# A two-layer graph kernel: a deeper gather ring, four look-up buffers, and another order of vector work in the third layer

### Which function is being tuned?

```python
def _L0_gnn_ref(x, edge_index, num_layers):
    src, dst = edge_index
    cnt = jax.ops.segment_sum(jnp.ones((edge_index.shape[1],), x.dtype), dst, num_segments=N)
    denom = jnp.maximum(cnt, 1.0)[:, None]
    final = x * 0.25
    for _ in range(3):
        summed = jax.ops.segment_sum(x[src], dst, num_segments=N)
        x = summed / denom
        final = final + x * 0.25
    return final
...
x = _layernorm(x + _L0_gnn_ref(x, edge_index, 3))          # x is 100000 x 32, 50000 edges sorted by dst
x = _layernorm(x + _L1_gnn_ref(x, edge_index, edge_attr_16, ...))  # MLPs on edges, then on nodes
```

### Which lines change?

It does three things. The first layer's ring has 65 chunks: the 16 new ones lie in the tiles `y_out`, `z` and `sq`, which nothing else uses before the third layer; GpSimd's wait for a free place is now on the chunk 65 back. The look-up rows have four buffers, the two new ones in the tile `x_in`, and a load waits for the buffer's use four loads back. In the loop over chunks the call of `adds(n - 1)` stands behind the blend and the norm passes, where it stood right behind `products(n)`. The amounts of gathered, multiplied and added data are the same.

```diff
--- before.py
+++ after.py
@@ -111,7 +111,9 @@
     WC = 8
     REACH = 11
     CTILES = NCH * CW
-    RING = NCH // 2
+    HALF = NCH // 2
+    SPARE_ROWS = 16
+    RING = HALF + SPARE_ROWS
     BITS = 16
     V = 6
     PACK = 512 // V
@@ -277,7 +279,8 @@
                 dst_hot = [carve([P, U, P], BF16, 2) for _ in range(HOTS)]
                 table_i, hi_i, lo_i = (carve([P, WORDS], I32) for _ in range(3))
                 table16 = [carve([P, WORDS], BF16, 2) for _ in range(2)]
-                src_rows = [carve([P, 2, CE], F16, 2) for _ in range(2)]
+                ROWS = 4
+                src_rows = [carve([P, 2, CE], F16, 2) for _ in range(ROWS - 2)]
                 off_lane, src_hot = [carve([P, CE], BF16, 2) for _ in range(2)], [carve([P, CE], BF16, 2) for _ in range(HOTS)]
                 lane_p = carve([P, 1])
                 lower, ones16, zeros16 = carve([P, P], BF16, 2), carve([P, P], BF16, 2), carve([P, P], BF16, 2)
@@ -293,7 +296,6 @@
                 packed = carve([P, CTILES, V])
                 assert taken[0] <= nat_words
 
-                ring = [tmp(f"ring{q}", [P, U, D]) for q in range(RING)]
                 into = tmp("into", [P, TILES, WB])
                 into_c = tmp("into_c", [P, CTILES, WC])
                 lane_at, lane_c_at = tmp("lane_at", [P, TILES]), tmp("lane_c_at", [P, CTILES])
@@ -305,6 +307,11 @@
                 late = [tmp(f"late{q}", [P, CW, D]) for q in range(LATE)]
                 x_in, x1_in, y_out = pair("x_in", [P, GB, D]), pair("x1_in", [P, GB, D]), pair("y_out", [P, GB, D])
                 z, sq = tmp("z", [P, GB, D]), tmp("sq", [P, GB, D])
+                src_rows += [t[:, :, :].rearrange("p b d -> p (b d)").bitcast(F16).rearrange("p (c e) -> p c e", c=2)
+                             for t in x_in]
+                ring = [tmp(f"ring{q}", [P, U, D]) for q in range(HALF)]
+                ring += [t[:, U * q:U * q + U, :] for t in (*y_out, z, sq) for q in range(GB // U)]
+                assert len(ring) == RING
                 avg, var, rs, inv = (tmp(n, [P, GB]) for n in ("avg", "var", "rs", "inv"))
 
                 def fsem(name):
@@ -326,7 +333,7 @@
                          "rel_row_ready", "rel_spread", "list_ready", "lanes_off"))
                 slot_ready = fsem("slot_ready")
                 kept = [fsem(f"kept{q}") for q in range(GATHERS)]
-                rows_in = [fsem(f"rows_in{h}") for h in range(2)]
+                rows_in = [fsem(f"rows_in{h}") for h in range(ROWS)]
                 gathered = [fsem(f"gathered{q}") for q in range(GATHERS)]
                 stored = [fsem(f"stored{j}") for j in range(STORES)]
                 x_read, y_stored = [fsem(f"x_read{h}") for h in range(2)], [fsem(f"y_stored{h}") for h in range(2)]
@@ -626,9 +633,9 @@
                         for c in range(NCH):
                             h = c % 2
                             if shared(c + 1):
-                                dve.wait_ge(rows_in[(c + 1) // 2 % 2], 16 * ((c + 1) // 4 + 1))
+                                dve.wait_ge(rows_in[(c + 1) // 2 % ROWS], 16 * ((c + 1) // 2 // ROWS + 1))
                                 hold(dve, looked, c + 2 - HOTS)
-                                v.tensor_scalar(src_hot[(c + 1) % HOTS], src_rows[(c + 1) // 2 % 2][:, (c + 1) % 2, :],
+                                v.tensor_scalar(src_hot[(c + 1) % HOTS], src_rows[(c + 1) // 2 % ROWS][:, (c + 1) % 2, :],
                                                 lane_p, None, ALU.is_equal).then_inc(src_hot_too, 1)
                             dve.wait_ge(looked, c + 1)
                             hold(dve, chosen_ready, c - 1)
@@ -781,8 +788,6 @@
                         for n in range(3 * NCH):
                             k, c = divmod(n, NCH)
                             products(n)
-                            if c:
-                                adds(n - 1)
                             if k == 1 and c >= 7 and c % 2:
                                 blend((c - 7) // 2)
                             if k == 2 and c < LAST_BLENDS:
@@ -794,6 +799,8 @@
                                     centre((c - 5) // 2)
                                 elif c >= 6:
                                     spread_of((c - 6) // 2)
+                            if c:
+                                adds(n - 1)
                             if c == NCH - 1:
                                 adds(n)
                         spread_of((NCH - 6) // 2)
@@ -921,13 +928,13 @@
 
                         saved = 0
                         for i in range(NCH // 2):
-                            hold(sp, off_ready, alone_under(2 * i - 2))
-                            hold(sp, src_hot_too, shared_under(2 * i - 2))
-                            sp.dma_start(src_rows[i % 2], lane_dram[2 * i:2 * i + 2, :].unsqueeze(0).broadcast_to(
-                                [P, 2, CE])).then_inc(rows_in[i % 2], 16)
+                            hold(sp, off_ready, alone_under(2 * i - 2 * ROWS + 2))
+                            hold(sp, src_hot_too, shared_under(2 * i - 2 * ROWS + 2))
+                            sp.dma_start(src_rows[i % ROWS], lane_dram[2 * i:2 * i + 2, :].unsqueeze(0).broadcast_to(
+                                [P, 2, CE])).then_inc(rows_in[i % ROWS], 16)
                         sp.wait_ge(place_ready, 2)
                         sp.dma_start(place_dram, place_nat).then_inc(ids_out, 16)
-                        while saved < RING:
+                        while saved < HALF:
                             keep(saved)
                             saved += 1
                         sp.wait_ge(slot_ready, 2)
@@ -1011,9 +1018,9 @@
                         for c in range(NCH):
                             if shared(c):
                                 continue
-                            act.wait_ge(rows_in[c // 2 % 2], 16 * (c // 4 + 1))
+                            act.wait_ge(rows_in[c // 2 % ROWS], 16 * (c // 2 // ROWS + 1))
                             hold(act, src_hot_ready, k - 1)
-                            nc.scalar.activation(off_lane[k % 2], src_rows[c // 2 % 2][:, c % 2, :], ACT.Square,
+                            nc.scalar.activation(off_lane[k % 2], src_rows[c // 2 % ROWS][:, c % 2, :], ACT.Square,
                                                  bias=neg_lane_no2, scale=2.0).then_inc(off_ready, 1)
                             act.wait_ge(off_ready, k + 1)
                             hold(act, looked, c - HOTS + 1)
```

### What did one profiled run look like?

One profiled execution on the slowest core, in us unless ns is written; L12 is line 12 of the kernel. 1 busy time (PEld: TensorE's weight loads), 2 busy tenths in 40 slices (PEclk: granted clock), 3 DMA queues, 4 the chain that ended last, 5 costly groups with the idle time before them and its releaser, 6 DMA issues. The chain is left out here.

```text
span 2622.7 us, 61835 instructions
## 1 busy us (share of the span) xinstructions
PE 1750.3 (67%) x18555; PEld 1200.2 (46%) x18555; DVE 2052.1 (78%) x6323; ACT 1213.1 (46%) x2923; POOL 1752.3 (67%) x1492
## 2 busy tenths in 40 slices
PE   0233447764666555555488798888888888848886
PEld 0222336653433333333256555555555555536664
DVE  3976988873666577777789888888889888828887
ACT  0867137762444344455444444444444444426664
POOL 5877427776777675554178888888888888853331
PEclk9999997765666555555589988888988888869998
DMA  1034204443898822222355555555555555537775
GB/s 41 14 92 110 71 26 139 122 130 95 204 209 202 198 68 82 82 83 86 103 97 99 97 97 91 95 97 93 91 98 96 90 93 96 87 80 198 193 192 127
DMA packets 550465, 286.06 MB, mean 109 GB/s; under 512 B 351728, under 2 KB 468312, under 8 KB 550336
## 3 DMA queue, kind: packets, MB, share of 16 engines
q1 hardware_dynamic: 351484, 236.05, 32.6%
q0 software_dynamic: 87808, 22.57, 11.9%
q10 hardware_dynamic: 111044, 26.04, 5.1%
HBM read 180.97 MB, written 103.48 MB: 108 GB/s over the span
## 5 line engine op out<-in xcount | busy, mean ns | idle before, releaser
L881 PE MATMUL bank<-spread,lanes 128*128 128x128 f32 (+1 forms) x1568 | 543.4, 508 | 352.4 <-ACT lanes L1040 171.8
L1704 POOL DMA_INDIRECT backward<-h_sums,h_put_src x392 | 635.4, 1621 | 138.6 <-issue 82.6
L881 PEld LDWEIGHTS bank<-spread,lanes 128*128 128x128 f32 x1568 | 364.0, 292 | 531.2 <-ACT lanes L1040 335.0
L422 POOL DMA_INDIRECT ring<-in_x_dram,src_get x392 | 405.1, 1034 | 213.1 <-issue 187.3
L739 DVE TENSOR_TENSOR node_sums<-node_sums,bank 128x128 f32 (+1 forms) x784 | 276.7, 353 | 158.9 <-PE bank L881 68.9
L439 POOL DMA_INDIRECT late<-means,get_c x196 | 194.7, 993 | 140.3 <-DVE spread L721 75.3
L1694 POOL DMA_INDIRECT h_y_src<-y_rows,get_c x196 | 210.8, 1076 | 105.3 <-issue 105.3
L1040 ACT ACTIVATE lanes<-off,one 128x256 f32<-128x256 f32 (+1 forms) x294 | 159.7, 543 | 255.4 <-PE bank L881 250.4
L439 POOL DMA_INDIRECT ring<-means,get_c x196 | 204.0, 1041 | 72.5 <-issue 59.5
L1966 PE MATMUL bank<-h_unpack,h_s_part 128*32 128x512 bf16 x588 | 207.1, 508 | 0.0
L1579 PE MATMUL bank<-h_hi,h_hot 128*128 128x32 bf16 x1568 | 131.0, 179 | 51.6 <-DVE node_sums L1587 51.4
(11 more groups left out here) (296 smaller groups left out, 5099.6 us busy)
## 6 DMA issues: line engine op xcount, KB each, us to landing
means<-node_sums SPq DMA_DIRECT2D x98, 256.0 KB, 2.4
backward<-zeros SPq DMA_DIRECT2D x98, 256.0 KB
h_y_win<-y_lanes SPq DMA_DIRECT2D x392, 64.0 KB
h_rows<-src_padded SPq DMA_DIRECT2D x98, 256.0 KB
node_sums<-lane_dram SPq DMA_DIRECT2D x49, 256.0 KB
x_in<-means SPq DMA_DIRECT2D x49, 256.0 KB
y_rows<-y_out SPq DMA_DIRECT2D x49, 256.0 KB, 2.2
y_lanes<-y_out SPq DMA_DIRECT2D x49, 256.0 KB, 2.9
```

Source lines behind the costliest of these rows:

```text
L422: pool.indirect_dma_start(ring[n % RING][:, u, :], None, x, bass.IndirectOffsetOnAxis(get[SRC][:, n, u:u + 1].bitcast(U32), 0)).then_inc(g ...
L881: ins = nc.tensor.matmul(bank[h][:, u * w:(u + 1) * w], lanes[h][:, u, :], spread[h][:, u * w:(u + 1) * w], start=True, stop=True)
L1704: pool.indirect_dma_start(backward[u // 2], bass.IndirectOffsetOnAxis(ix_put[m % 2][:, u:u + 1].bitcast(U32), 0), sums[m % 2][:, u, 0:D], ...
```

### How fast was the old version?

| | |
|---|---|
| time, median of 3 runs | 2626.62 us (2623.26 to 2628.64) |
| profiled execution, time | 2625.21 us |
| profiled execution, span | 2622.7 us |
| busy VectorE (DVE) | 2052.1 us, 78% |
| busy GpSimd (POOL) | 1752.3 us, 67% |
| busy TensorE (PE) | 1750.3 us, 67% |
| busy ScalarE (ACT) | 1213.1 us, 46% |
| granted TensorE clock, mean | 0.794 |

### What happened to the run time?

The kernel now needs 3.9% less time.

The kernel after takes 2523.73 us (median of 4 runs, 2521.53 to 2529.28), beside 2627.63 us for the kernel before in the same comparison: a ratio of 0.9605, 95% interval 0.9577 to 0.9633. The profiled execution has a span of 2519.3 us, 103.4 us less than before.

A forecast was written before the change was run, and what follows sets the result against it. Limits: ScalarE in the look-up, GpSimd's gathers then the consumers in the first layer, VectorE in the third. 2626.6 - 50 (list and ring) - 47 (third layer) gave about 2530 us; predicted 2532 us, range 2512 to 2568.

The forecast's parts named there:

- the three stretches: Look-up, first layer and third layer, each with its own limit; together 50 and 47 us were to go.
- Look-up: Making of the list: four buffers remove nearly all of 27 us of ScalarE's waits; list ready at about 347, not 372 us.
- First layer: With 65 places GpSimd never stops, gathers end at about 554 us; consumers set the end at about 573 us, was 625.
- the term "about 50 us" of list and ring together: Earlier list and ring of 65 places together: first layer ends at about 573 us instead of 625, about 50 us gained.
- Third layer: Norm passes first: a pair of chunks falls from 7.26 to about 6.2 us; 46 pairs give about 47 us.
- The second layer keeps its time: Second layer, bound by gathers: no change in time.
- The edge and node stages keep their times: Stages outside the three layers and the look-up; the prediction named the edge stages and claimed no change.
- The way to the other side: First layer slows to 3.4 us a chunk against 2.3, losing 108 us: about 2638 us; slower had chance 0.04.

### Why was the prediction right, and where it missed?

The forecast was 2532 us (2512 to 2568), and 2523.73 us was measured; the gain was put at 97 us and came to 103.9 us. Nearly all of it comes from the three stretches that the forecast named, but the terms were mis-sized and one stretch was thought not to move. That the total came so close is in part luck: the start and the first layer gave 61.5 us for a forecast of about 50, the third layer 35.9 for 47, and these two errors of 11 us cancel.

The main cause of the gain is that waits in the first layer and ahead of it went: ScalarE's for the look-up's rows of lanes (38.0 us), GpSimd's stand with a full ring (71.8 us at its longest), and with it VectorE's wait for late gathers at the layer's end. 61.5 of the 103.4 us by which the profiled span fell are there already when the second layer's first gather is issued (at 576.8 us, where it was 638.3). With only the order of the adds changed back, the kernel kept that gain and took 2563.86 us beside 2623.96 us of the kernel before. The third layer's order makes most of the rest: with the order undone the layer took 363.6 us, with it 327.1 us.

- *Look-up: the wait of about 27 us for rows of lanes goes, the list comes 25 us earlier.* Right in mechanism. Of the 38.0 us that ScalarE waited for rows nothing is left; 6.9 us of the 10.7 us at the start became a wait for TensorE. The look-up's last choice starts at 241.2 us instead of 273.4, and the first product at 340.8 us instead of 370.1, 29.3 us earlier. The stretch between the two grew from 96.7 to 99.6 us, as foreseen, because gathers now run beside it to the end: VectorE's 392 comparisons for the list took 80.2 us from first to last start instead of 77.4, and 81.1 us with the ring of 65 alone.
- *First layer: GpSimd never stops, the consumers set the end at about 573 us.* Right: the longest pause of GpSimd before the first product fell from 71.8 to 0.3 us, and the last add of the first layer ends at 572.3 us. That the end was met so closely is again luck: the products began some 9 us before the 350 us assumed, a chunk took 2.34 us rather than 2.3, and 4.4 us lay between the last product and the end of the last add. The size of the gain was wrong for another reason: the forecast, with 625 less 573 us, took 625 us as the end of the stretch before, which is when the last gather is issued (624.4 us); the last add ended at 633.9 us. So the term "about 50 us" of list and ring together measured 61.5 us. Each half alone was worth about as much: four row buffers alone took 2593.98 us, the ring of 65 alone 2596.93 us, beside 2623.96 us. The two gains, 31.4 and 28.8 us at the second layer's first gather, add up to 60.2 of the 61.5 us, since each shortens another limit: the list moves the start of the consumers, the ring takes the gathers out of their way.
- *Third layer: a pair of chunks, with the norm of one group, falls from 7.26 to about 6.2 us, 47 us in all.* This is the term that failed in size. The wait of 1.22 us behind the late matmul went, and came back as 1.37 us with the order undone. But the pair fell to 6.41 us only, and the layer gained 35.9 us. The forecast priced the newly exposed loads of the bases (offsets into `node_sums` that VectorE loads into registers ahead of its adds) at too little: 7.26 less 1.22 us leaves 6.04, so its 6.2 us gave them under 0.2 us a pair. Where they are issued ahead of the wait for the mean, with nothing else changed, the pair takes 5.79 us and the kernel 2497.24 us; so they had cost 6.41 - 5.79 = 0.62 us a pair. Before the change no gap for them was seen; by the order of the code they ran during the longer wait for the matmul, or behind two queued operations.
- *The second layer keeps its time.* It took 270.9 us instead of 276.1. In the traces with the old order it took 276.1, 275.6, 273.5 and 272.4 us, with the new order 270.9 and 270.4 us. With the order alone changed back it took 275.6 us, so the order seems to give some us there too, but single traces of the old order spread by 3.7 us, and what it does there was not isolated.
- *The edge and node stages keep their times.* Right: 1344.5 us after the third layer, and 1345.3 us before.

The way to the other side, a denser first layer that slows itself to 3.4 us a chunk by the clock or by DMA traffic, did not come: between 420 and 460 us the granted clock was 0.69 before and 0.71 after, the DMA share 0.43 and 0.48, and the chunk took 2.3 us in both.

The gap of 0.5 us that the third layer's timeline shows ahead of these adds is why instructions that no row of the profile counts must be priced. The Trainium skill, page "Perfetto Trace Analysis", section "Sequencer Loop", says that a sequencer pushes engine instructions into a queue but executes control instructions itself, in its microcode. The trace agrees: adds behind two queued operations (the product and the spread of squares) start without a gap, adds behind one (the centring, 0.69 us, which waits for the mean) start 0.5 us late, and the gap closes when the loads go ahead of that wait.

### What carries over to other kernels?

- A producer that runs ahead into a full ring has lost that time for good when it is slower than its consumers: see which of the two sets the end (here 5.1 us a chunk for gathers, 2.3 us for sums), give the ring as many places as its longest stand is worth, and look for memory that lies idle in that stage.
- When work is reordered to hide a wait, ask what was hidden behind that wait: here two register loads ahead of the adds needed queued work in front of them, and behind a wait and one operation of 0.69 us they left VectorE idle for 0.5 us.
- A stage's end is the last result, not the last issue of its input: between the two lay 9.5 us here (624.4 and 633.9 us).

### What did the runs show of the hardware?

- A wait's named releaser can be a mere coincidence: the profile put 0.46 to 0.52 us ahead of the adds down to a matmul that ended at that time, and moving only the base loads removed it. With the loads between the two, the adds start 1.22 us after the centring starts (1000.78 to 1002.00 us); with the loads moved away, 0.61 us.
- GpSimd's gathers kept their pace of 1.25 us (0.95 us each and 0.30 us between) while VectorE was busy without a pause on 16-bit comparisons; VectorE itself went slower beside them: 392 comparisons took 80.2 us, and 77.4 us before the change, where the gathers stopped part of the way through.
- In the kernel after, the granted clock was 0.71 to 0.76 in the windows of the first layer from 380 to 580 us, and 0.50, that is 1.2 GHz, in those of the third from 900 to 1180 us. The kernel before had 0.50 to 0.67 in the windows from 940 to 1260 us. With the bases loaded early, the third layer's window from 980 to 1020 us had 0.59, with 56 matmul records in it instead of 52.
